# Waits on semaphores left out of five instruction streams of an attention and mixture-of-experts kernel

### What is the reference?

```python
def attention(q, k, v):                       # of each token: 16 heads of 8 features
    # heads are split out, and a causal mask over 16 x 16 heads is laid on scores
    # softmax over the heads that are left, times v
    ...
def ffn(x):
    shared = silu(x @ sw1) * (x @ sw3) @ sw2                  # H = 256
    logits = x @ router_w.T + experts_bias                    # 8 experts
    rw, sel = top_k(logits, 2);  rw = softmax(rw)
    moe = sum over the 2 chosen experts e: rw_e * (silu(x @ w1[e]) * (x @ w3[e])) @ w2[e]
    return moe + shared
x = x + tanh(g_xattn) * attention(layernorm(x), ctx, ctx)
x = x + tanh(g_ffn) * ffn(layernorm(x))
```

### Which lines change?

Waits are left out where an earlier instruction of the same engine, or the one that is waited for, has waited for as much. On SP the waits for `tab`, the scatters and `zeroed` stay at the first block of a chunk only, and those for a buffer stay only where the pair that frees it is another than that of the block before. On ACT `gated` has no more wait for `eo`. For the other edits the program asks in PE's written order which unit stands first (`on_pe`), and keeps the wait where the order doesn't cover it. The computation, the orders, the buffers and all other waits are as before.

```diff
+    PE_AT = {unit: at for at, unit in enumerate(ORDER["pe"])}
+    def on_pe(first, then):
+        return PE_AT[first] < PE_AT[then]
+    def up_unit(n):
+        return "up" + SEQ[n][0], SEQ[n][1]
...
-                sp.wait_ge(s["tab"], c + 1)
+                if r == 0:
+                    sp.wait_ge(s["tab"], c + 1)
                 at = sp.value_load(table[r:r + 1, c:c + 1], min_val=0, max_val=E * SPAN - 1)
-                if b >= WR:
+                if b >= WR and (b == WR or RPAIR[BLOCKS[b - WR]] > RPAIR[BLOCKS[b - WR - 1]]):
                     sp.wait_ge(s["gu"], PLACE["R", RPAIR[BLOCKS[b - WR]]] + 1)
...
-                sp.wait_ge(s_sc[c % 2], SCATTERED[c])
-                if c in LAST:
-                    sp.wait_ge(s["zeroed"], 16 * (1 + E * (SET[c] + 1)))
-                if b >= XG:
+                if r == 0:
+                    sp.wait_ge(s_sc[c % 2], SCATTERED[c])
+                    if c in LAST:
+                        sp.wait_ge(s["zeroed"], 16 * (1 + E * (SET[c] + 1)))
+                if b >= XG and (b == XG or RPAIR[BLOCKS[b - XG]] > RPAIR[BLOCKS[b - XG - 1]]):
                     before = RPAIR[BLOCKS[b - XG]]
                     sp.wait_ge(s_ys[before % YR], 16 * posted(before))
...
             def inner(n):
                 dve.wait_ge(s["sil"], n + 1)
-                need(dve, s["y"], n - 1)
+                if n >= 2 and not on_pe(("down", n - 2), up_unit(n)):
+                    dve.wait_ge(s["y"], n - 1)
...
             def gated(n):
                 act.wait_ge(s["gu"], n + 1)
-                need(act, s["eo"], n - 1)
...
             def turned(i):
                 act.wait_ge(s["xt"], i + 1)
-                if i >= 3:
+                if i >= 3 and not on_pe(("upR", i - 3), ("tr", i)):
                     act.wait_ge(s["gu"], PLACE["R", i - 3] + 1)
...
             def up_shared(j):
-                pe.wait_ge(s["xntc"], HALVED[c + 1])
-                need(pe, s["eo"], n - 1)
+                if not on_pe(("logit", c), ("upS", j)):
+                    pe.wait_ge(s["xntc"], HALVED[c + 1])
+                if n >= 2 and not on_pe(("down", n - 2), ("upS", j)):
+                    pe.wait_ge(s["eo"], n - 1)
...
             def up_routed(i):
-                pe.wait_ge(s["turned"], i + 1)
-                need(pe, s["eo"], n - 1)
+                if i + 1 == len(RPAIRS) or not on_pe(("tr", i + 1), ("upR", i)):
+                    pe.wait_ge(s["turned"], i + 1)
+                if n >= 2 and not on_pe(("down", n - 2), ("upR", i)):
+                    pe.wait_ge(s["eo"], n - 1)
...
             def look_up(i):
-                pe.wait_ge(s["tab"], c + 1)
+                if r == 0:
+                    pe.wait_ge(s["tab"], c + 1)
```

### What did one profiled run look like?

The page is one execution under the profiler, slowest core; times in us unless marked ns, Lnnn a source line. Parts: engine busy times, 40 slices in busy tenths (PEclk is TensorE's granted clock), DMA queues, the critical chain, the costliest instruction groups (busy, mean ns, idle before and its releaser), DMA issues.

```text
span 782.8 us, 12809 instructions
## 1 busy us (share of the span) xinstructions
PE 528.6 (68%) x3304; PEld 446.3 (57%) x3304; DVE 523.0 (67%) x1290; ACT 260.5 (33%) x618; POOL 371.2 (47%) x377
## 2 busy tenths in 40 slices
PE   0352987889397759875988376817882783785873
PEld 0341576667257646765676346716582773775862
DVE  7889986799798679856997398728982741112121
ACT  1222261516226151614361224404262150331331
POOL 2015047356644746472847476453447064354433
PEclk9976999799799969988999587968997796997996
DMA  7111561054147116524461167721651442679662
GB/s 259 30 54 39 139 197 46 24 162 114 55 121 224 45 47 197 173 86 123 123 208 38 44 183 191 187 79 38 175 145 62 123 132 80 178 202 278 201 187 73
DMA packets 74774, 99.08 MB, mean 127 GB/s; under 512 B 12286, under 2 KB 43922, under 8 KB 74704
## 3 DMA queue, kind: packets, MB, share of 16 engines
q1 hardware_dynamic: 63376, 75.55, 32.5%
q0 software_dynamic: 11040, 22.71, 10.7%
q10 hardware_dynamic: 288, 0.00, 0.0%
HBM read 73.90 MB, written 28.69 MB: 131 GB/s over the span
## 4 chain that ended last, share of the span: by engine, by line
PE 28%; DVE 18%; issue 17%; another core or an unknown queue 13%; SPq 12%; DMA 6%; ACT 4%; POOL 1%; POOLq 0%; ACTq 0%; DVEq 0%
PE ps_g L1024 7%; PE ps_o L967 6%; PE ps_y L1051 5%; DMA xr<-rows_in 4%; SPq L460 4%; SPq L463 3%; SPq L471 3%; DVE prod L666 3%; PE ps_g L1011 3%; PE ps_o L965 3%; DVE pv L698 3%; DVE sc L671 3%; DVE eo L821 2%; ACT xn L877 2%
## 5 line engine op out<-in xcount | busy, mean ns | idle before, releaser
L596 POOL DMA_INDIRECT ybuf<-yr,xr x163 | 182.6, 1120 | 165.2 <-ACT yr L930 118.4
L1051 PE MATMUL ps_y<-w2s,eo 128*128 (+1 forms) x908 | 142.9, 306 | 96.1 <-DVE xo L827 44.9
L1024 PE MATMUL ps_g<-xrT,wq 128*128 128x128 f32 x1304 | 182.0, 297 | 25.2 <-issue 22.5
L1051 PEld LDWEIGHTS ps_y<-w2s,eo 128*128 128x128 f32 x908 | 125.8, 213 | 114.1 <-issue 78.1
L821 DVE TENSOR_TENSOR eo<-sil,ps_g 128x512 f32<-128x512 f32 (+1 forms) x116 | 77.4, 671 | 167.3 <-ACT sil L914 88.6
L1024 PEld LDWEIGHTS ps_g<-xrT,wq 128*128 128x128 f32 x1304 | 173.1, 213 | 26.8 <-issue 23.7
L588 POOL DMA_INDIRECT rows_in<-xn,idx x128 | 131.3, 1026 | 39.3 <-issue 39.0
L914 ACT ACTIVATE sil<-ps_g 128x512 f32<-128x512 f32 (+1 forms) x116 | 67.6, 589 | 174.9 <-remote 62.9
L563 POOL TENSOR_TENSOR rstd<-ve,mhalf 128x8 f32<-128x8 f32 (+1 forms) x18 | 32.6, 1809 | 165.0 <-DVE nmean L646 165.0
L666 DVE TENSOR_TENSOR prod<-xn,ct 128x512 f32<-128x512 f32 (+21 forms) x144 | 93.4, 651 | 2.0 <-issue 2.0
L671 DVE TENSOR_REDUCE sc<-prod 128x64 f32<-128x512 f32 (+21 forms) x144 | 92.8, 648 | 0.0
(11 more groups left out here) (94 smaller groups left out, 403.6 us busy)
## 6 DMA issues: line engine op xcount, KB each, us to landing
wq<-wall SPq DMA_DIRECT2D x163, 256.0 KB
xr<-rows_in SPq DMA_DIRECT2D x163, 65.0 KB
xo<-ybuf POOLq DMA_DIRECT2D x10, 512.0 KB
xt<-in_x SPq DMA_DIRECT2D x7, 512.0 KB
ct<-in_ctx SPq DMA_DIRECT2D x7, 512.0 KB
out<-xo SPq DMA_DIRECT2D x7, 512.0 KB
ybuf<-yr,xr POOLq DMA_INDIRECT x163
rows_in<-empty SPq DMA_DIRECT2D x40, 65.0 KB
```

The costliest lines, as they stand in the source:

```text
L596: pool.indirect_dma_start(ybuf, bass.IndirectOffsetOnAxis(ap=xr_i[:, BLOCK[c, r + a] % XG, D + 1:DW], axis=0), yr[:, i % YR, a], None, bou ...
L1024: last = nc.tensor.matmul(ps_g[n % 2][:, q // HC, q % HC, a * P:(a + 1) * P], wq[:, b % WR, q * P:(q + 1) * P], xrT[:, i % 3, a * P:(a + 1 ...
L1051: last = nc.tensor.matmul(ps_y[:, a * D:(a + 1) * D], eo[:, n % 2, c, a * P:(a + 1) * P], w[:, c * D:(c + 1) * D], start=(c == 0), stop=(c ...
```

### How fast was the old version?

| | |
|---|---|
| median of three timed executions | 786.95 us |
| the profiled execution | 784.51 us |
| its span, first to last instruction | 782.8 us |
| busy: PE, DVE, POOL, ACT | 528.6, 523.0, 371.2, 260.5 us |
| mean granted TensorE clock | 0.86 of full speed |
| moved by DMA | 99.08 MB, 127 GB/s in the mean |
| instructions | 12809 |

### What happened to the run time?

The edit saved 0.84% of the run time.

The kernel after takes 780.69 us (median of 20 runs, 771.43 to 786.82), the kernel before 787.37 us (20 runs, 779.07 to 794.13). The ratio is 0.9916 with a 95% interval of 0.9891 to 0.9942: 6.6 us, or 0.84%, faster.

A forecast was written before the change was run, and what follows sets the result against it. Chain: PE 28%, DVE 18%, issue 17%, unrecorded releases 13%; late in the run, SP block after block. Profiled 784.51 us less 2.0 from SP gives 782.5; the runs' median lies 2.4 above the profiled one, so 785.0; range 778.5 to 791.

The forecast's parts named there:

- the faster rivals: Two alternatives with more gain: a higher instruction price in crowded stretches (781.5, chance 0.25), a price for every wait (780, 0.06).
- SP's slot: On SP ahead of L471, a wait that is its own instruction costs 0.06 us a block, bounds 0.03 and 0.12.
- every wait has a price: Rival on SP: each wait costs 0.06 us even without its own instruction, 6.8 us gain, 780 us; chance 0.06.
- SP's blocks: The end of the run sees 45 SP blocks by the chain's 10%; 33 taken, 2.0 us gain.
- ACT, DVE and PE at nothing: 363 EVENT_SEMAPHOREs removed on these three engines gain 0, since the wait behind them comes last anyway.
- the late wait behind them: On ACT, DVE and PE, the wait ending last hides the removed ones; without this cover, 363 slots make 22 us.
- an earlier `sil`: Sign on ACT: sil starting nearer the end of PE's multiplication would show that the claimed cover wasn't there.
- The seven long waits: ACT's xrT waits at seven pairs, 11 to 15 us each, stay and end near POOL's scatters' ends.
- Crowded stretches: Rival: in 15 SP blocks slowed during POOL's transfers, one instruction less is worth 0.22 us; 781.5 us, chance 0.25.
- Full rings: Rival: SP's earlier issue queues more weights in DMA, PE's 8.20 us wait for rows recurs; 793 us, chance 0.14.

The follow-up runs named there:

- e9: Kernel before with four already-passed EVENT_SEMAPHOREs more ahead of the xr transfer in SP's last 38 blocks: 796.80 us, ratio 1.0130.
- e10: Kernel before with four already-passed EVENT_SEMAPHOREs more ahead of the xr transfer in SP's blocks 0 to 124: 803.35 us, ratio 1.0198.
- e1_sp: Kernel before with only SP's waits left out, those of ACT, DVE and PE kept: 785.57 us, ratio 0.9940.
- e2_rest: Kernel before with only the waits of ACT, DVE and PE left out, SP's kept: 785.01 us, ratio 0.9932.
- e5_pe: Kernel before with only PE's part of the change, 86 EVENT_SEMAPHOREs fewer: 785.81 us, ratio 0.9989.
- e6_act_dve: Kernel before with only ACT's and DVE's part of the change, 188 and 90 EVENT_SEMAPHOREs fewer: median 784.26 us, ratio 1.0026.
- e12_dve_ahead: Kernel before with four already-passed EVENT_SEMAPHOREs more ahead of every eo on DVE, 464 in all: 797.01 us, ratio 1.0113.
- e11_act_ahead: Kernel before with four already-passed EVENT_SEMAPHOREs more ahead of every silu on ACT, 464 in all: 794.23 us, ratio 1.0077.

### Why was the prediction right or wrong?

**The number: inside the range by luck.** The forecast itself, with its own range of 782 to 788, expected 2.0 us of gain, and the runs show 6.6. The measured 780.69 lies in the wide range of 778.5 to 791.0 only because of the room left for the faster rivals, and both of these fell.

**SP's slot: right.** 0.06 us a block was estimated; 0.070 went with the change and 0.067 to 0.076 came with each added instruction. No price stands on waits that an instruction carries: 313 of SP's 563 waits sat on an instruction that stays (154 at the register load, 75 at L463, 84 at L471), the other 250 stood in the 155 EVENT_SEMAPHOREs, and the period fell by 0.070, not by the 0.2 of "every wait has a price". That rival falls, though its 780 is near the time measured.

**SP's blocks: mis-sized.** I took the chain's share of SP, 10% or 45 blocks, and 33 of these. The doses of e9 and e10 measure 96 of 163. With 155 instructions at 0.070 that is 155 x 0.070 x 96/163 = 6.4 us, where e1_sp measured 4.7 [2.2, 7.3] and the prediction had 2.0. My reason for cutting 45 to 33 (what SP gains ahead of a wait for `wq` is waited away) fits the half of the early blocks that doesn't count, and none of the late ones. It also left out the six waits at L463 without a record of a releaser, 56.7 us. The chain was a poor counter: it follows one line of releases in one execution, and SP's streams have 12% of it before, 9% in e1_sp, 10% in e2_rest and 3% after.

**ACT, DVE and PE at nothing: wrong**, and this is the step that failed. The 364 instructions that I had costed at nothing, since the late wait behind them was to cover them, are worth 5.4 us [2.5, 8.2] in e2_rest. The doses price an instruction at 0.013, 0.019 and 0.013 us, so 188, 90 and 86 of them would be 2.5 + 1.7 + 1.1 = 5.3 us. Proportion down from four instructions to one is an assumption here, and on the second chip e5_pe and e6_act_dve together make 4.4 us by the medians of all runs and nothing by the ratios, so the size is less sure than the sign. I argued that the stream passes the early wait while the engine waits for the late one. On the unit itself that mostly holds: `sil` starts a median of 0.023 us behind `gu` before, after, and with four more instructions. In the doses it fails behind an instruction that is held by a wait of its own. Then the waits are passed only from its start on, and are covered only by its duration: 34 of 116 `eo` in e12_dve_ahead and 12 of 116 `sil` in e11_act_ahead started within 0.1 us of the end of their own EVENT_SEMAPHORE. For the change itself this explains next to nothing. Before, 18 of 114 `eo` and 4 of 114 `sil` started so, and 12 of the 18 stand at waits that the change keeps; the other 10 make at most 0.6 us (6 x 0.068 + 4 x 0.055, the slots of one wait), not five. Where the remainder enters is open: no unit's start in the profile of e2_rest shows it, and from the start of the last `down` to that of the next multiplication up PE steps 0.111 us in the median, with the wait and without. What I said would unmask a missing cover, an earlier `sil`, was the wrong sign to watch.

The Trainium skill (Advanced Engine Details and Errata, Engine Queue Depths) gives ScalarE and VectorE queues of eight instructions. If eight places meant that a stream reads that far past an instruction that waits, the four waits ahead of `eo` would have been passed in DVE's idle 1.39 us. The record of e12_dve_ahead at 62.647 shows that they weren't, so the measurement decides against taking that depth for a cover.

**The seven long waits: right, but for their size.** They are there again, with 74.3 us instead of 70.3, and the gain isn't in them. Not all are "11 to 15 us each": those of the pairs 28 and 47 were 3.18 and 4.83 us already in the kernel before, and that of pair 56 is 17.95 after.

**Crowded stretches: fell**, though its 781.5 is the nearest of all the numbers. By it an instruction in a crowded block is worth 0.22 us. With the prediction's 15 such blocks (60 of the instructions), the 148 instructions added between block 125 and 162 in e9_sp_late would have made 60 x 0.22 + 88 x 0.067 = 19 us. The stretch took 96.6 us, and 85.4 to 90.4 with SP's blocks as they were, so 6.2 to 11.2 for the 148, 0.042 to 0.076 each: about the price in a free block.

**Full rings: fell.** The DMA share of 718 to 744 us rose from 0.75 to 0.82, PE waited for rows for 7.34 us once, and the kernel is faster.

The sum with the measured terms is 6.4 + 5.3 = 11.7 us, more than the 6.6 [4.6, 8.6] of the whole change. Either a slot taken from one stream is waited for in part on the other, or removing one instruction saves less than a quarter of what adding four costs, or the prices hold something else that came with the added instructions, such as the clock; no run here separates these.

### What carries over to other kernels?

A wait that the instruction itself carries was free here, and one that became an instruction of its own took a slot of 0.06 to 0.1 us on its stream: count instructions, not waits, write the wait that comes last first, so that it is the one carried, and don't take an engine's idle time for cover where the instruction in front of the wait is held by a wait of its own. How much of a stream's time reaches the end is better measured by a dose (a few passed waits in one part of the loop) than read from the chain of one execution.

### What did the runs show that I had not expected?

- Slots of EVENT_SEMAPHOREs that stand back to back and are passed, from start to start: 0.062 us on SP, 0.077 on ACT, 0.098 on DVE and 0.106 on PE with two semaphores each; 0.055 on ACT and 0.068 on DVE with one. The durations in the profile (28, 38 and 50 ns on SP, ACT and DVE) are about half of what an instruction takes of its stream.
- Of these slots all reach the end of the run late on SP (10.2 us of 38 x 0.27), 46% in its early blocks (15.6 of 125 x 0.27), 20% on DVE (0.019 of 0.098), 17% on ACT and 12% on PE, though DVE and PE are idle for about a third of the span and ACT for two thirds.
- On DVE, in e12_dve_ahead, a wait whose count had long been reached was never passed while the instruction ahead was held by its own wait (36 of 36 places); it began 0.013 us behind that instruction's start at the earliest.
- In the kernel before SP's stream paused for about 0.31 us at 10 of the 15 places that come round every 128 of its instructions, and at 13 of the 15 an 8 KB transfer of the instruction queue followed within 1.5 us.
